# Prob sums of a streamed softmax: GpSimd adds tiles 1 to 8 and half of the last batch, VectorE adds the rest

## What was changed

GpSimd makes additions 1 to 8 of batches 0 to 2, then the rope sum and the low key parts of the next but one batch, and in the last batch the twelve additions of the first half of the queries. VectorE makes additions 9 to 12 of batches 0 to 2: the ninth before its reduction 14, the tenth ahead of the shift, the other two around the copy of the turned keys. ScalarE takes the high key parts at unit 21 in place of 11. The sum over the heads of a later weight is cut into pieces of two heads, and the layer norm of the first self-attention's tile 0 moves from the start of the last batch to the end of batch 2.

```
-KEY_HIGH_U = 11
+KEY_HIGH_U = 21
-ADD_MAX = (2, 4, 7)
-ROPE_K, KEY_LOW_K = 4, 7
+POOL_ADDS = 8
+ADD_MAX = 14
+NORM_U = 23
-EARLY = {0: (("norm", "att0", 0), ("context",)), 5: ...
+EARLY = {0: (("context",),), 5: ...
...
+        def last_add(engine, u):          # was a function of VectorE alone
+            b = B - 1
+            t, part = unit(b, u)
+            cols = slice(QC // 4 * part, QC // 4 * part + QC // 4)
+            engine.wait_ge(exp_done, UNITS * b + u + 1)
+            if t == 1 and part == 0:
+                engine.wait_ge(sum_ready, b - 1)
+            engine.wait_ge(sum_added[b % 2], ADDS * (b // 2) + last_adds(u) - 1)
+            out = sums[b % 2][0:rows(t), :, cols]
+            before = last_probs(u - 1)[0:rows(t)] if t == 1 else out
+            engine.tensor_tensor(out, before, last_probs(u)[0:rows(t)], ALU.add).then_inc(sum_added[b % 2], 1)
... GpSimd
-                for n, heads in enumerate((8, 4, 2)):
-                    pool.tensor_tensor(wo1[:, 0:heads, :], wo1[:, 0:heads, :], wo1[:, heads:2 * heads, :], ALU.add).then_inc(heads_summed, 1)
+                for heads in (8, 4, 2):
+                    for h in range(0, heads, 2):
+                        pool.tensor_tensor(wo1[:, h:h + 2, :], wo1[:, h:h + 2, :], wo1[:, heads + h:heads + h + 2, :], ALU.add).then_inc(heads_summed, 1)
...
             def add_probs(b):
-                for k in range(len(ADD_MAX) + 1, ADDS + 1):
-                    if b < 2 and k == ROPE_K:
-                        rope_sum(pool, b + 2)
-                    if b < 2 and k == KEY_LOW_K:
-                        key_lows(pool, b + 2)
+                for k in range(1, POOL_ADDS + 1):
                     pool.wait_ge(exp_done, UNITS * b + 2 * k + 2)
...
+                if b < 2:
+                    rope_sum(pool, b + 2)
+                    key_lows(pool, b + 2)
...
             for b in range(B - 1):
                 add_probs(b)
             sum_heads()
+            add_row("att0", 0)
+            for u in range(1, KT):
+                last_add(pool, u)
... ScalarE, after its exponential of unit u
+                    if b == B - 2 and u == NORM_U:
+                        norm("att0", 0)
... VectorE
                 for u in range(UNITS):
-                    if u % KT:
-                        last_add(u)
+                    if u > KT:
+                        last_add(dve, u)
...
                 for i in range(MAXES):
-                    if i in ADD_MAX:
-                        add_probs(b, ADD_MAX.index(i) + 1)
+                    if i == ADD_MAX:
+                        add_probs(b, POOL_ADDS + 1)
...
                     if b == 2 and i == OUT_MAX:
                         add_out(0)
+                        norm_stats("att0", 0)
                     take_max(b + 1, i)
+                add_probs(b, POOL_ADDS + 2)
                 shift(b + 1)
+                if b == 2:
+                    norm_rows("att0", 0)
+                if b == 0:
+                    rope_products(3)
+                add_probs(b, POOL_ADDS + 3)
                 if b + 2 < B:
                     copy_keys(b + 2)
-                if b == 0:
-                    rope_products(3)
+                add_probs(b, POOL_ADDS + 4)
```

More of the change, by code:

```diff
@@ L93 @@
 STAGES = {"att0": 0, "ffn": 1, "cross": 2, "att1": 3, "experts": 4}
-EARLY = {0: (("norm", "att0", 0), ("context",)), 5: (("turn", "att0", 0),), 14: (("project", 0, 0),), 17: (("scores", 0, 0),),
+EARLY = {0: (("context",),), 5: (("turn", "att0", 0),), 14: (("project", 0, 0),), 17: (("scores", 0, 0),),
          19: (("probs", 0, 0),), 21: (("mix", 0, 0),), 22: (("norm", "ffn", 0),), 24: (("turn", "ffn", 0),)}
@@ L186, in others, with layernorm_stats @@
         self.wait()
-def layernorm_rows(dve, steps, x_tiles, out_tiles, stats, mv, root):
+def layernorm_stats(dve, steps, x_tiles, stats, mv):
     n = len(x_tiles)
@@ L197, in layernorm_rows @@
     steps.last(last)
+def layernorm_rows(dve, steps, x_tiles, out_tiles, mv, root):
     steps.others(2)
-    for t in range(n):
+    for t in range(len(x_tiles)):
         last = dve.tensor_scalar(out_tiles[t], x_tiles[t], mv[:, t, 0:1], root[:, t:t + 1], ALU.subtract, ALU.mult)
@@ L668, in sum_heads @@
                 pool.wait_ge(own_in, 16 * OWN_COUNT)
-                for n, heads in enumerate((8, 4, 2)):
-                    pool.tensor_tensor(wo1[:, 0:heads, :], wo1[:, 0:heads, :], wo1[:, heads:2 * heads, :], ALU.add).then_inc(heads_summed, 1)
-                    pool.wait_ge(heads_summed, n + 1)
+                for heads in (8, 4, 2):
+                    for h in range(0, heads, 2):
+                        pool.tensor_tensor(wo1[:, h:h + 2, :], wo1[:, h:h + 2, :], wo1[:, heads + h:heads + h + 2, :], ALU.add).then_inc(heads_summed, 1)
+                    pool.wait_ge(heads_summed, H // 2 - heads // 2)
                 pool.tensor_tensor(wo1_sum[:, :], wo1[:, 0, :], wo1[:, 1, :], ALU.add).then_inc(heads_summed, 1)
             def add_probs(b):
-                for k in range(len(ADD_MAX) + 1, ADDS + 1):
-                    if b < 2 and k == ROPE_K:
-                        rope_sum(pool, b + 2)
-                    if b < 2 and k == KEY_LOW_K:
-                        key_lows(pool, b + 2)
-                    pool.wait_ge(exp_done, UNITS * b + 2 * k + 2)
-                    pool.wait_ge(sum_added[b % 2], ADDS * (b // 2) + k - 1)
-                    pool.tensor_tensor(sums[b % 2][0:rows(k), :, :], sums[b % 2][0:rows(k), :, :], probs[k % RING][0:rows(k), :, :], ALU.add).then_inc(sum_added[b % 2], 1)
+                for k in range(1, POOL_ADDS + 1):
+                    pool.wait_ge(exp_done, UNITS * b + 2 * k + 2)
+                    if k == 1 and b >= 2:
+                        pool.wait_ge(sum_ready, b - 1)
+                    if k > 1:
+                        pool.wait_ge(sum_added[b % 2], ADDS * (b // 2) + k - 1)
+                    before = probs[0] if k == 1 else sums[b % 2]
+                    pool.tensor_tensor(sums[b % 2][:, :, :], before[:, :, :], probs[k % RING][:, :, :], ALU.add).then_inc(sum_added[b % 2], 1)
+                if b < 2:
+                    rope_sum(pool, b + 2)
+                    key_lows(pool, b + 2)
             def add_row(stage, t):
@@ L1043, in add_probs @@
                 dve.wait_ge(exp_done, UNITS * b + 2 * k + 2)
[L1044 to L1063, removed]
+                dve.wait_ge(sum_added[b % 2], ADDS * (b // 2) + k - 1)
+                dve.tensor_tensor(sums[b % 2][0:rows(k), :, :], sums[b % 2][0:rows(k), :, :], probs[k % RING][0:rows(k), :, :], ALU.add).then_inc(sum_added[b % 2], 1)
             def last_batch():
@@ L1108, in join, with norm_stats @@
                 dve.tensor_tensor(att_row[s], bank[JOIN_BANKS[s][1]][:, 0:D], own[f"bo{s}"][:, :], ALU.add).then_inc(rows_made, 1)
-            def norm(stage, t):
+            def norm_stats(stage, t):
                 if stage == "att0":
@@ L1116, in norm, with norm_rows @@
                 one = slice(t, t + 1)
-                layernorm_rows(dve, Steps(dve, ln_steps[t], LN_STEPS * STAGES[stage]), [x_res[:, t, :]], [y[:, t, :]],
-                               stats[:, one, :], mv[:, one, :], root[:, one]).then_inc(y_ready[t], 1)
+                layernorm_stats(dve, Steps(dve, ln_steps[t], LN_STEPS * STAGES[stage]), [x_res[:, t, :]], stats[:, one, :], mv[:, one, :])
+            def norm_rows(stage, t):
+                one = slice(t, t + 1)
+                layernorm_rows(dve, Steps(dve, ln_steps[t], LN_STEPS * STAGES[stage] + 2), [x_res[:, t, :]], [y[:, t, :]],
+                               mv[:, one, :], root[:, one]).then_inc(y_ready[t], 1)
+            def norm(stage, t):
+                norm_stats(stage, t)
+                norm_rows(stage, t)
             def project(s, t):
@@ L1251, in _ @@
             dve.wait_ge(x_in, 16)
-            layernorm_rows(dve, Steps(dve, ln0_steps), [x_res[:, t, :] for t in range(GT)], [y_first[:, t, :] for t in range(GT)],
-                           stats[:, :, :], mv[:, :, :], root[:, :]).then_inc(rows_ready, 1)
+            steps = Steps(dve, ln0_steps)
+            x_tiles = [x_res[:, t, :] for t in range(GT)]
+            layernorm_stats(dve, steps, x_tiles, stats[:, :, :], mv[:, :, :])
+            layernorm_rows(dve, steps, x_tiles, [y_first[:, t, :] for t in range(GT)], mv[:, :, :], root[:, :]).then_inc(rows_ready, 1)
             dve.wait_ge(turns_in, 16)
@@ L1522, in join_weights @@
                     pe.wait_ge(own_in, 16 * OWN_COUNT)
-                    pe.wait_ge(heads_summed, 4)
+                    pe.wait_ge(heads_summed, H // 2)
                     pe.wait_ge(norm_done, B + 2)
```

## The program it belongs to

```
x = x + L0_xattn(layernorm(x), ctx)     # 16 heads, 64 queries, 1601 keys of width 64:
    kv_rope = ctx * cos + rotate_half(ctx) * sin
    scores  = q_r @ k_r.T               # per head, both joined from weights
    ctx_c   = softmax(scores) @ kv_rope
    out     = (ctx_c @ w_kc_kv per head) @ Wo.T
x = x + L0_attn(layernorm(x))           # then ffn by blocks, L1 cross attention,
...                                     # L1 attention, experts
```

## Where the time went without the edit

| | |
|---|---|
| time, median of 2 runs | 277.04 us (276.76 to 277.32) |
| profiled execution | 278.51 us; span of its slowest core 276.6 us |
| busy: TensorE (PE) / VectorE (DVE) / GpSimd (POOL) / ScalarE (ACT) | 247.9 / 173.9 / 105.2 / 121.8 us |
| batches 0, 1, 2, 3 by the timeline, about | 58.6 to 87.6, to 120.4, to 157.2, to 198 us |

### Profiler output for the unedited kernel

One profiled execution on the slowest core, in us unless ns is written; L12 is line 12 of the kernel. 1 busy time (PEld: TensorE's weight loads), 2 busy tenths in 40 slices (PEclk: granted clock), 3 DMA queues, 4 the chain that ended last, 5 costly groups with the idle time before them and its releaser, 6 DMA issues.

```text
span 276.6 us, 4273 instructions; the slowest of 8 cores (272.4 to 276.6 us)
## 1 busy us (share of the span) xinstructions
PE 247.9 (90%) x1683; PEld 139.3 (50%) x1683; DVE 173.9 (63%) x263; ACT 121.8 (44%) x242; POOL 105.2 (38%) x58
## 2 busy tenths in 40 slices
PE   6389899979999899997999999969999799879996
PEld 2376644534443343443445545535687387455543
DVE  0116668839754999529983499978664535563353
ACT  1015353365546553564442775424543374353330
POOL 0000201020699949994199997000006003203222
PEclk9656999999999999999999999979999999999888
DMA  5999983995000100029930000000000000000001
GB/s 151 216 297 315 305 337 69 216 336 158 1 4 7 25 0 0 2 43 333 328 111 4 0 0 2 1 2 0 1 2 0 0 2 0 0 2 0 0 1 38
DMA packets 10564, 22.91 MB, mean 83 GB/s; under 512 B 2644, under 2 KB 6492, under 8 KB 9904
## 3 DMA queue, kind: packets, MB, share of 16 engines
q1 hardware_dynamic: 10544, 22.64, 28.1%
HBM read 19.98 MB, written 0.26 MB: 73 GB/s over the span
## 4 chain that ended last, share of the span: by engine, by line
PE 58%; DVE 16%; DMA 8%; SPq 7%; issue 6%; ACT 5%; DVEq 0%; ACTq 0%
PE v_bank L1461 9%; PE s_bank L1439 6%; PE s_bank L1446 5%; PE m_bank L1409 5%; DVE shared L1063 5%; PE m_bank L1723 4%; DMA shared<-in_wq 3%; DVE maxes L1002 3%; DVE shared L1049 3%; DMA q_shift<-lows 3%; PE v_bank L1475 2%; DMA keys<-keys 2%; PE w_bank L1506 2%; PE m_bank L1628 1%; SPq L630 1%
## 5 line engine op out<-in xcount | busy, mean ns | idle before, releaser
L685 POOL TENSOR_TENSOR shared<-shared 128x1024 f32<-128x1024 f32 (+1 forms) x27 | 65.8, 2436 | 29.9 <-DVE shared L1049 23.0
L1002 DVE TENSOR_REDUCE maxes<-m_bank 128x1 f32<-128x801 f32 (+1 forms) x64 | 61.0, 979 | 23.0 <-PE m_bank L1409 19.0
L803 ACT ACTIVATE shared<-s_bank 128x512 f32<-128x512 f32 (+1 forms) x78 | 45.4, 597 | 47.5 <-PE s_bank L1446 47.4
L1439 PE MATMUL s_bank<-q_both,keys 128*64 128x512 f16 (+1 forms) x200 | 40.6, 387 | 2.1 <-DMA q_shift<-lows 0.8
L1446 PE MATMUL s_bank<-q_shift,keys 65*64 65x512 f16 (+1 forms) x200 | 40.2, 383 | 0.7 <-ACT q_shift L774 0.7
L1461 PE MATMUL v_bank<-shared,kv_area 128*64 128x512 f32 (+1 forms) x156 | 40.1, 593 | 0.0
L695 POOL TENSOR_TENSOR x_res<-x_res,turned_area 128x256 f32<-128x256 f32 x4 | 3.4, 838 | 72.4 <-DVE queries_area L200 72.4
L1409 PE MATMUL m_bank<-keys,q_both 128*64 128x512 f16 x192 | 24.5, 335 | 2.9 <-DVE maxes L1002 2.9
L1439 PEld LDWEIGHTS s_bank<-q_both,keys 128*64 128x64 f16 (+1 forms) x200 | 11.6, 109 | 26.9 <-issue 12.0
L568 POOL TENSOR_TENSOR kv_area<-rope 128x832 f32<-128x832 f32 x3 | 6.8, 2272 | 41.7 <-DVE rope L980 41.7
L1063 DVE TENSOR_TENSOR shared<-shared 128x512 f32<-128x512 f32 (+1 forms) x24 | 20.0, 835 | 3.2 <-ACT shared L805 1.7
(11 more groups left out here) (305 smaller groups left out, 378.7 us busy)
## 6 DMA issues: line engine op xcount, KB each, us to landing
wo<-in_wo SPq DMA_DIRECT2D x2, 2048.0 KB, 10.2
shared<-in_wq SPq DMA_DIRECT2D x4, 512.0 KB, 10.5
rope<-in_w SPq DMA_DIRECT2D x2, 1024.0 KB, 9.5
rope<-in_experts SPq DMA_DIRECT2D x1, 2048.0 KB, 16.1
shared<-in_wkc SPq DMA_DIRECT2D x4, 384.0 KB, 8.3
rope<-in_ctx SPq DMA_DIRECT2D x4, 384.0 KB
q_both<-q_hi SPq DMA_DIRECT2D x4, 256.0 KB, 5.0
rope<-in_turns SPq DMA_DIRECT2D x1, 832.0 KB, 7.3
```

The source lines that it names most:

```text
L685: pool.tensor_tensor(sums[b % 2][0:rows(k), :, :], sums[b % 2][0:rows(k), :, :], probs[k % RING][0:rows(k), :, :], ALU.add).then_inc(sum_a ...
L803: act.activation(probs[k % RING][0:rows(t), half, :], s_bank[u % 2][0:rows(t), :], ACT.Exp).then_inc(exp_done, 1)
L1002: dve.tensor_reduce(maxes[:, g, part:part + 1], m_bank[k][:, 0:end - first], AX.X, ALU.max).then_inc(max_taken, 1)
L1439: pe.matmul(part, k_both[b][:, keys_at], unit_queries(q_both[:, b, :, :], b, u), start=True, stop=False)
```

## A guess before measuring

TensorE was taken to have work nearly always in the four batches, so only its gaps and lowered clock could be regained. 277 us less 8 us of gain plus 6 us of batch-end price gave 275 us, range 269.5 to 280.5.

## Timing with the edit

Slower: a run takes 1.2% more time than it did.

The changed kernel takes 281.35 us in the median of 11 runs, against 278.14 us for the kernel before beside it; the ratio is 1.0124 (95% interval 1.0073 to 1.0175), so it is slower by 1.2%. Of the thirteen executions whose cores are on record nine count as fast; their median is 280.47 us, which is above 278.14 us too, by 0.8%. The profiled execution took 280.23 us, with a span of 278.2 us on its slowest core, core 1. The spans of its eight cores run from 272.8 to 278.2 us (before: 272.4 to 276.6 us); the slowest one sets the time.

A forecast was written before the change was run, and what follows sets the result against it.

The forecast's parts named there:

- The gains: TensorE's gaps and lowered clock in batches 1, 2 and the last: 8 us given back at most.
- 2.6 us of a wait in the last batch: Last batch's first half: TensorE waits 2.6 us for held values behind VectorE's late additions; this wait was to go.
- 1.8 us of lowered clock behind it: Behind the last batch's gap: clock 0.89 for 16 us, about 3.5 us at half clock, worth 1.8 us, mostly regained.
- some 3 us of gaps early in batches 1 and 2: Early gaps, 2.0 us in batch 2 and about a microsecond in batch 1, shrink as three additions leave VectorE's reductions.
- The price in waits: Batch ends: GpSimd's late rope sum and VectorE's additions ahead of the shift lose 3, 2 and 1 us in batches 0-2.
- ScalarE's wait for GpSimd's rope sum at unit 21 of batch 0: Batch 0: rope sum ends near 84 to 85 us; ScalarE waits from near 82 us, holding back its exponentials.
- the net: Whole kernel: 277 us less 8 us of gain plus 6 us of price gives 275 us.
- the case against it: Gaps ending batches 0 and 1 lower the clock, keys come late: 6 us more cost, half the gain, 285 us; slower 0.13.
- the late copy of the keys: In the 285 us case: the copies of the keys come late behind additions 11; no separate size given.

## Review

### Why the prediction was wrong

The forecast was 275 us, a small gain, with 280.5 us as its upper end; measured were 281.35 us against 278.14 us, 1.2% slower. **The main cause: VectorE's additions 9 and 10 stand ahead of the shift (made of the next batch's maxima) that TensorE needs at unit 24 of a batch's 26; on the slowest core TensorE waits 2.06, 0.97 and 2.90 us at the ends of batches 0, 1 and 2 and runs at 1.2 in place of 2.4 GHz after the first and the last of these waits.** With the tenth addition alone behind the shift, the kernel took 275.79 us against 278.34 us (ratio 0.9886). With the waits left and TensorE kept busy in them by spare matmuls, the clock stayed up and the ratio was 0.996 (0.9936 to 0.9985) in place of 1.0124: the clock is some 4.5 us (3 to 6 us by the intervals of the two ratios), against 3.4 us (1.24%) that were lost in all.

- *The gains: right, a little too large.* Counted were 8 us at most: 2.6 us of a wait in the last batch and 1.8 us of lowered clock behind it, and some 3 us of gaps early in batches 1 and 2. With the clock kept up the last batch took 41.3 us in place of 44.8, so 3.5 us of the 4.4. Batch 2 grew from 37.24 to 38.06 us, by 0.8 us, although a wait of 2.9 us had come into it, so 2.1 us came back there; batch 1, on cores at full clock, shrank by 0.5 us with a new wait of 0.97 us, so 1.5 us. Together 7.1 us. Batch 0, where no gain was counted, grew by 2.3 us, about its wait.
- *The price in waits: right in its sum by luck, wrong in its parts.* Counted were 3, 2 and 1 us at the ends of batches 0, 1 and 2; measured are 2.06, 0.97 and 2.90 us, 5.9 us in all. Batch 2 was undersized: the moved norm's moments (0.43 and 0.18 us) stand ahead of the last two reductions as well, and the two additions take 1.73 and 1.65 us in place of 1.21 us while GpSimd sums the heads. Batches 0 and 1 were put too high. The other part of the forecast price was ScalarE's wait for GpSimd's rope sum at unit 21 of batch 0: the sum took 1.95 us in place of up to 2.93 and ended at 80.4 us in place of 84 to 85, and ScalarE's wait was 1.31 us and shows as no wait of TensorE behind it.
- *The step that failed: the net, 8 us of gain less 6 us of price, put the lowered clock behind the new waits at nothing.* It cost some 4.5 us. The forecast took the lowered clock as something the change gives back, since it had seen it behind the 2.6 us wait of the last batch, and put the same effect of the new waits only into the case against it, with a time of 285 us and behind batches 0 and 1. It came behind batches 0 and 2; the late copy of the keys in the same case did not come (on core 1 VectorE's copy in batch 0 itself waited 2.57 us for TensorE). A short stretch of half clock made the stage after it 1.6 us longer (batch 1: 33.9 against 32.3 us; last batch: 42.9 against 41.3 us). On three of eight cores the stretch behind batch 2 lasted 13.7 to 17.1 us, and their last batch took 46.5 to 47.4 us, 5.2 to 6.1 us more than at full clock. The measured terms add up: 7.1 us of gain less 5.9 us of waits leave about 1 us, which is what was measured with the clock kept up (277.46 us against 278.55 us), and the clock's 4.5 us turn that into the loss.
- *Slowest core.* The sum was worked out for one core. In the profiled execution cores 1, 3 and 7, with the long stretch, had spans of 278.2, 278.0 and 276.5 us, the other five 272.8 to 276.2 us. The 276.2 us of cores 4 and 5 hold some 3 us from a granted clock of 0.81 in their last 22 us, which four cores of the profile before show as well. Over nine executions the mean of the eight cores' spans was 276.0 us and the longest span 278.8 us in the mean, against 274.0 and 276.8 us over thirteen of the kernel before: the average core lost the same 2 us as the slowest. So the long stretch decides which core comes last, but the loss is not that of a few unlucky cores alone.
- *GpSimd's pace* was not the trouble: with the last batch's first half back on VectorE the kernel took 282.02 us against 278.55 us.

Why the half clock lasted 3.4 us on five cores and 13.7 to 17.1 us on three behind waits of the same length is open; no run here tells it. No run kept GpSimd away from VectorE's additions either, so their longer times are read from the rows alone.

### What to carry to other kernels

When an engine off the critical path is given work, ask where in its order the one small result stands that TensorE waits for, and put the bulk work behind it, not ahead: here a reduction of 0.15 us stood behind an addition of 1.21 us. Price each new idle time of a TensorE that has been full twice: its length, and the stage behind it at half clock, which here cost 1.6 us behind a short stretch and 5.2 to 6.1 us behind a long one. And look ahead one more wait: with the ninth addition also moved behind the shift, the additions stood ahead of the next copy of the keys, TensorE waited 1.89 us there, and nothing was gained over moving the tenth alone (275.81 us and 275.79 us, 0.9895 and 0.9886 of the kernel before).

### What the runs showed that was not expected

- In the profile of the changed kernel the granted clock fell to 0.50 behind batch 0 on five of the six cores that waited 2.06 us and on neither of the two that waited 1.4 us, and behind the 2.9 us of batch 2 on all eight. With the last batch's first half back on VectorE the same two waits lowered it on six of eight cores and on all eight, with one long stretch, of 17.1 us. With the tenth addition moved it fell behind waits of 1.05 us on no core and of 1.45 us on one of eight. With twelve spare matmuls in the 2.9 us it did not fall on any. The Trainium skill's TensorE: Matmul & The Clock Gate (Part 1: The HAM clock gate) puts it as "the default state is throttled, and activity releases the throttle"; the run with spare matmuls agrees, ratio 0.996 in place of 1.0124.
- VectorE's addition of 128 x 1024 takes 1.21 us alone. Begun while an instruction of GpSimd was running, it took what was left of that instruction and 1.08 us more: 2.48 us with 1.40 us left of the rope sum (batch 0), 1.65 us with 0.57 us left of the head sum's last step (batch 2). In the other order GpSimd had the longer time: its 128 x 256 addition, begun 0.16 us behind one of VectorE, took 1.64 us in place of 0.72 us, and VectorE's took 1.21 us. So in these rows the one that begins second nearly stands still until the first is done. The Trainium skill's GPSIMD Engine Reference (1. Specifications) says that the two engines share SBUF interfaces and contend when VectorE has two SBUF inputs; these times agree with that.
- Cutting GpSimd's head sum into pieces cost it little, 9.85 us in seven pieces against 9.17 us in three. With it and the norm's earlier place, VectorE's scaling of the norm's rows took 0.40 us in place of the 6.10 us that it had stood beside the head sum in the kernel before; which of the two did it was not tried apart.
